# The last quarter of Q's second block is stacked by selection matmuls instead of through DRAM

## The chip, the cores and the metric

The kernel runs on the 8 cores of one Trainium2 chip, each core with its own program copy and no exchange between them: core c works on batch element c // 4 and delivers the 256 tokens of its quarter. The metric is device microseconds of the slowest core, the median of several runs. One execution was taken by the profiler on all 8 cores.

## The reference

Two cross-attention layers on x (2 x 1024 x 256), 16 heads of 16 columns. The first attends to a context of 77 rows; the second is self-attention over the 1024 rows, cross-attention over 77, and an MLP.

```python
# layer 0, queries = x, keys = values = ctx_1024 (2 x 77 x 256)
Q = queries @ Wq + bq
K = keys @ Wk + bk
V = values @ Wv + bv
scores = jnp.einsum('hbqd,hbkd->hbqk', Qh, Kh) * scale
attn = jax.nn.softmax(scores, axis=-1)
out = jnp.einsum('hbqk,hbkd->hbqd', attn, Vh)
x = merged(out) + queries
...
# layer 1: x = x + self-attention(layernorm(x)); x = x + cross-attention(layernorm(x), ctx)
# x = x + gelu(layernorm(x) @ w1.T + b1) @ w2.T + b2
```

The change lies in layer 0, in the way its Q gets into the layout of the scores.

## The kernel before

**Tiles and layout.** Layer 0 runs over all 1024 tokens in two blocks of 512 (`NB`, `BLK`). Q is computed transposed, 128 columns (8 heads) by 512 tokens: `("q0", tb, mc)`, with tb the block and mc the column half. ScalarE writes the rounded upper part into `parts` (L761), VectorE the remainder (L865). For the scores these are stacked: `QK[tb]` holds for each of 8 head pairs a 128 x 512 tile, with the high, low and high part of both heads in fixed partitions, so that one matmul gives the product at nearly full precision.

**Two ways of stacking.** A step `("rq0", n)` does one pair, n from 0 to 7 in block 0 and 8 to 15 in block 1: two matmuls with a selection matrix `sel` (L599) into one bank of PSUM, which ScalarE (even n, L782) or VectorE (odd n, L869) copies to `QK`. In the kernel before, 12 of the 16 pairs go that way. The last four (block 1, heads 8 to 15) are written to DRAM by three DMAs (`("store", "q0", 1, 1)`, L473) and read back into the four tiles by two (`("load", "q0", 1, 1)`, L461). Because that load leaves some partitions of the four tiles untouched, GpSimd sets them to zero at the start (the entry `"QK1"` of `zeroing`).

**Units.** Layer 0 is 8 units u of four heads and 512 tokens: units 0 to 3 are block 0, 4 to 7 block 1. In the loop of `make_plan` unit u holds:

- `s0` u, 0 to 3: four score matmuls (L683), each followed by an exponential on ScalarE (L835) through three banks;
- `pv0` u-1: the values' matmuls of the unit before (L718), whose sums ScalarE copies to `pvT` (L848);
- `max0` u+3, tiles 0 to 3: scores in the other direction, two matmuls each (L625), for the row maxima, which VectorE reduces (L917). They need the stacked pairs of unit u+3;
- `rows0` u+2: the maxima of two units ahead, transposed (L650), copied (L925) and sent by SP into `QK` (L494);
- `out0` u-1: transposes of the values' sums (L654), divided on VectorE (L934, L940).

The maxima of unit 6 (`LATE0`) all stand behind the scores of unit 3; they are the first that read the last four pairs. Those of unit 7 stand in unit 4.

**What sets the order.** `PLAN` is one list, written by hand, which every engine's program walks through, each taking its own steps. All engines but PE's weight loads work in this order. Side results (`max0`, `rows0`, `out0`, `rq0` among them) take the four banks of a ring (`RING`) in turn, so that a step waits until the reader of the fourth step before it is done. SP issues its DMAs in the list's order too, and a wait of SP holds up all behind it.

**After layer 0** come the projections `q1`, `k1`, `v1`, the second layer's score units `s1` (L679) with their values, and the rest on the core's 256 tokens.

Of the kernel before, what the change touches and what calls it, by code (L numbers as in the profile page):

```python
# [15 lines left out]
FP32 = mybir.dt.float32  # L16
# [6 lines left out]
BATCH, SEQ, DIM = 2, 1024, 256  # L23
# [9 lines left out]
KC = DIM // P  # L33
# [5 lines left out]
TPB = BLK // P  # L39
NT = SEQ // P  # L40
OT = OWN // P
QUAD = 4
NQUAD = HEADS // QUAD
PAIRS = HEADS // 2
# [27 lines left out]
def make_plan():  # L72

    def maxes0(u, tiles):
        return [("max0", u, v) for v in tiles] if u < UNITS0 else []

    def halves(tb, js):  # L90
        return [("half1", tb, j) for j in js]


    plan = [("warm", "start", 8), ("k0", 0), ("warm", "q0", 3), ("q0", 0, 0), ("k0", 1), ("rk0", 0)]
    plan += [("rq0", 0), ("rq0", 1), ("q0", 0, 1), ("rq0", 2), ("rq0", 3)]
    plan += maxes0(0, range(3)) + [("rk0", 1)] + maxes0(0, range(3, 4)) + [("q0", 1, 0), ("rows0", 0)]
    plan += maxes0(1, range(3)) + [("v0",)] + maxes0(1, range(3, 4)) + [("rq0", n) for n in range(4, PAIRS)]
    plan += [("rows0", 1)] + maxes0(2, range(TPB)) + [("q0", 1, 1)]
    last = UNITS0 - 1
    for u in range(UNITS0):  # L100

        between = 0 if u + 3 == LATE0 else 2
        plan += [("s0", u, 0)] + maxes0(u + 3, range(between)) + [("s0", u, 1)]
        plan += [("rq0", PAIRS + n) for n in {0: (0, 1), 1: ()}.get(u, ())]
        plan += [("store", "q0", 1, 1)] if u == 0 else [("pv0", u - 1)]
        plan += [("s0", u, 2), ("s0", u, 3)] + ([("t1", 0, 0), ("t1", 0, 1)] if u == last else [])
        plan += ([("rows0", u + 2)] if u + 2 < UNITS0 else []) + maxes0(u + 3, range(between, TPB))

        plan += [("x1", u - 2)] if u >= 2 and u != last - 2 else []
        plan += [("stats", 0, 0, TPB)] if u == last - 2 else []  # L110
        plan += [("out0", u - 1)] if u else []
        plan += [("rq0", PAIRS + n) for n in {0: (2, 3)}.get(u, ())]
        plan += {1: [("load", "q0", 1, 1)], 4: [("x1", 3)], 5: [("rstd", 0, 0, TPB), ("ones", 0)], 6: [("norm", 0, 0, TPB)]}.get(u, [])

    plan += [("x1", last - 1), ("pv0", last), ("q1", 0), ("k1", 0, 0), ("out0", last), ("x1", last), ("stats", 0, TPB, NT)]
    plan += [("rq1", 0), ("q1", 1), ("rk1", 0, 0), ("rk1", 0, 1), ("rstd", 0, TPB, NT)] + halves(0, (0, 1))
    plan += [("norm", 0, TPB, NT), ("ones", 1), ("k1", 0, 1), ("v1", 0), ("rq1", 1), ("rk1", 0, 2), ("store", "k1", 0, 1)]
    plan += halves(0, (2, 3, 4)) + [("t1", 1, 0), ("t1", 1, 1), ("v1", 1), ("rk1", 0, 3), ("v1", 2), ("k1", 1, 0)]

    plan += halves(0, (5, 6, 7)) + [("load", "k1", 0, 1), ("v1", 3), ("rk1", 1, 0), ("rk1", 1, 1)] + halves(1, (0, 1, 2))  # L120
    plan += [("k1", 1, 1)] + halves(1, (3,)) + [("store", "k1", 1, 1), ("rk1", 1, 2), ("rk1", 1, 3)] + halves(1, (4, 5, 6, 7))
    plan += [("least1",)]
    maxes = [("max1", m // MAXES1, m % MAXES1) for m in range(MAXES1, NQUAD * MAXES1)]
    plan += [("v1", 4), ("v1", 5), ("v1", 6), ("rows1", 0), ("load", "k1", 1, 1)] + maxes[0:LEAD1]
    more = {0: [("v1", 7)], 1: [("rq1", 2)], 2: [("rq1", 3)], **{5 + n: [("fetch", "late", n)] for n in range(5)},
            11: [("fetch", "w1", 0)], 12: [("fetch", "w1", 1)], 13: [("fetch", "w2")], 21: [("split1", 0)], 22: [("split1", 1)],
            25: [("v2",)], 26: [("k2", 0)], 27: [("k2", 1)], 28: [("mask", 0), ("split2", 0)], 29: [("mask", 1), ("split2", 1)]}
    for t in range(UNITS1 + 1):
        g, kt = divmod(t, KT)
        if t < UNITS1:  # L130
            plan += [("s1", t, 0)] + maxes[LEAD1 + t:LEAD1 + t + 1] + [("s1", t, 1)]
        if t:
            plan += [("pv1", t - 1)]
        if kt == KT - LEAD1 + 1 and g + 1 < NQUAD:
            plan += [("rows1", g + 1)]
        if kt == 1 and g:
            plan += [("out1", g - 1)]
        plan += more.get(t, [])
    plan += [("warm", "out1", 3), ("out1", NQUAD - 1), ("warm", "ta1", 3)]
    plan += [("ta1", c) for c in range(KC)] + [("warm", "o1", 3)]  # L140
    for n, name in ((1, "o1"), (2, "o2")):
        for i in range(OT):
            plan += [(name, i), ("stats", n, i, i + 1), ("rstd", n, i, i + 1)]
        plan += [("norm", n, 0, OT)] + ([("gelu",)] if n == 2 else [("split2", 2), ("split2", 3)])
        plan += [("bvec", f) for f in range(FC // 2 * (n - 1), FC // 2 * n)]
        plan += [("warm", f"t{n + 1}", 8)] + [(f"t{n + 1}", c) for c in range(KC)] + [("warm", f"t{n + 1}b", 4)]
        if n == 1:

            steps = [(g, i) for g in range(NQUAD) for i in range(OT)]
            plan += [("q2", 0), ("q2", 1)]  # L150
            for m in range(len(steps) + LAG2):
                plan += [("s2", *steps[m])] if m < len(steps) else []
                plan += [("tp2", *steps[m - LAG2])] if m >= LAG2 else []
                plan += [("pv2", 0)] if m == LAG2 + len(steps) // 2 + 1 else []
            plan += [("pv2", 1), ("out2", 0), ("warm", "out2", 2), ("out2", 1)]
            plan += [("warm", "ta2", 3)] + [("ta2", c) for c in range(KC)] + [("warm", "o2", 3)]
    plan += [("up", f) for f in range(FC)] + [("down", i) for i in range(OT)]
    return plan
# [54 lines left out]

def xattn_kernel(nc, d_first, d_second, d_xT, d_sel, d_wv0, d_x, d_saw, d_late, d_rows, d_w1, d_w2, d_out):
    rows_of = {name: nc.dram_tensor(f"{name}_rows", [HEADS, BANDS * HD, n], FP32).ap()
               for name, n in (("q0", SEQ), ("k1", SEQ))}
    ctx = ExitStack()
    with ctx:
        def sb(name, shape, dt=FP32):
# [28 lines left out]
        QK = [sb(f"QK{n}", [P, PAIRS, BLK], F32R) for n in range(NB)]  # L248
# [31 lines left out]
        rstd = sb("rstd", [P, NT])  # L280
# [18 lines left out]
        high_ready = sem("high_ready")  # L299
        stored = [sem(f"stored{n}") for n in range(CHUNKS)]  # L300
        loaded = {}
        for piece in ("q0_1_1", "k1_0_1", "k1_1_1", "ones_0", "ones_1"):
            loaded[piece] = sem(f"loaded_{piece}")
        least_ready = sem("least_ready")
        mp_high, mp_ready = sem("mp_high"), sem("mp_ready")
# [92 lines left out]
        def zeroing():  # L398

            def denominators(values):  # L400

                return [(values[..., HD:VCOLS], 0.0), (values[..., HD:HD + 1], 1.0)]

            return {
                "Vst0": denominators(Vst0[0:CTX]), "ones2": [(ones2[:, :], 1.0), (nexp[:, :], -0.5)],
                "QK1": [(QK[1][:, PAIRS // KC:, :].bitcast(FP32), 0.0)],
                "Vst1": denominators(Vst1[:, :, :]), "Vst2": denominators(Vst2[0:CTX]),
            }

# [17 lines left out]
        def _(sp):  # L427
# [23 lines left out]
            def load(w):  # L451
                _load, name, tb, mc = w
                rows = rows_of[name][mc * NHEAD:(mc + 1) * NHEAD, :, tb * BLK:(tb + 1) * BLK].rearrange("(n s) r t -> s r n t", s=2)
                sp.wait_ge(*stored_by(w[1:]))
                if name == "q0":
                    sp.wait_ge(pool_zeroed, ZEROED["QK1"])
                else:
                    sp.wait_ge(st_done, (tb + 1) * NQUAD * QUAD)
                for s in range(2):
                    dst = QK[tb][s * HALF:s * HALF + BANDS * HD, mc * PAIRS // KC:(mc + 1) * PAIRS // KC, :]  # L460
                    sp.dma_start(dst.bitcast(FP32), rows[s]).then_inc(loaded[f"{name}_{tb}_{mc}"], 16)  # L461

            for w in PLAN:
# [21 lines left out]
                elif kind in ROWS:  # L485
# [4 lines left out]
                    n = PARTS * pairs * tiles  # L490
# [22 lines left out]
        def _(pe):  # L513
# [17 lines left out]
            def side(w):  # L531
# [83 lines left out]
                if kind == "max0":  # L615

                    pair, t0 = w[1] % NQUAD * 2, w[1] // NQUAD * TPB
                    pe.wait_ge(*READ["rk0", pair // (PAIRS // KC)])
                    if t0 == 0 or pair < PAIRS // KC:
                        for n in range(2):  # L620
                            pe.wait_ge(*READ["rq0", t0 // TPB * PAIRS + pair + n])
                    else:
                        pe.wait_ge(loaded[f"q0_{t0 // TPB}_{pair // (PAIRS // KC)}"], 16 * 2)
                    for n in range(2):
                        ins = mm(ps[:, 2 * n * CTX:2 * (n + 1) * CTX], QK[t0 // TPB][:, pair + n, out],  # L625
                                 Kc[:, 2 * (pair + n) * CTX:2 * (pair + n + 1) * CTX], start=True, stop=True)
                    return ins
# [509 lines left out]
```

## Time and profile before

| | us |
|---|---|
| median of 3 runs (range) | 206.2 (205.51 to 207.24) |
| the profiled execution, own time | 205.37 |
| its span, slowest core (core 1) | 203.3 |
| spans of all 8 cores | 198.0 to 203.3 |
| PE busy on core 1 | 182.0 of 203.3 |
| VectorE, ScalarE, GpSimd busy | 112.5, 105.4, 43.8 |

The span runs from the first to the last instruction of a core. The page of the profile, the chain of waits and the groups are those of the slowest core, core 1, unless another is named. "PEclk" or the granted clock is the share of TensorE's full speed (2.4 GHz) that it was given: 1.00 or 0.50 at any moment. In the rows by stretch stand its length, the busy time (and count of instructions) of PE, PEld (weight loads), DVE, ACT and POOL, then PEclk, the DMA engines' share and GB/s. A group's idle time is that of the engine just before it; a name in brackets behind `<-` is what ended it.

### The profile page before, as it was taken

To read this page: it belongs to the slowest core of one execution; us is meant where nothing else is said; L and a number is where in the kernel's file an instruction comes from. 1 tells how busy PE (TensorE), PEld (TensorE's weight loads), DVE (VectorE), ACT (ScalarE), POOL (GpSimd) and SP (SyncE) were. 2 spreads that over 40 slices of the span, in tenths; PEclk is the share of its full clock that TensorE was granted. 3 is DMA by queue.
4 is the path that set the end of the run, shared out by engine and by line. 5 is a ranking of instruction groups with operands and counts; after the bars stand their busy time and mean duration, and the time that the engine had idled before them with its cause. 6 is when DMAs were issued, how large, how long until landed. Compare 5 with 4: busy or idle time off the path is not lost.

```text
span 203.3 us, 3412 instructions; the slowest of 8 cores (198.0 to 203.3 us)
## 1 busy us (share of the span) xinstructions
PE 182.0 (90%) x1088; PEld 108.3 (53%) x1088; DVE 112.5 (55%) x233; ACT 105.4 (52%) x195; POOL 43.8 (22%) x96
## 2 busy tenths in 40 slices
PE   7179999996997999887799999999998998899994
PEld 3036665545433667545464454443443766557894
DVE  4033696664666395575956777750141549636660
ACT  2006425773787558432278776768783027640530
POOL 8300111142334120001001000019390290003100
PEclk9759999997899999999999999999999999999999
DMA  5895001472000004533800650540000000000001
GB/s 155 171 374 210 0 6 15 146 135 34 5 11 7 0 3 129 140 58 139 152 6 2 160 206 3 171 142 2 3 0 0 3 0 0 0 3 0 0 3 52
DMA packets 8735, 13.45 MB, mean 66 GB/s; under 512 B 560, under 2 KB 4848, under 8 KB 8720
## 3 DMA queue, kind: packets, MB, share of 16 engines
q1 hardware_dynamic: 8720, 13.25, 23.9%
q8 instruction: 10, 0.16, 0.4%
q14 instruction: 5, 0.04, 0.1%
HBM read 10.39 MB, written 2.62 MB: 64 GB/s over the span
## 4 chain that ended last, share of the span: by engine, by line
PE 64%; DVE 10%; ACT 4%; DMA 3%; issue 2%; SPq 1%; ACTq 0%; DVEq 0%
PE PV L718 12%; PE PS L679 9%; PE PS L642 6%; PE PS L518 6%; PE PS L523 5%; PE PS L729 4%; DVE na L916 4%; DMA QK<-q_rows 3%; PE PS L654 3%; PE PS L580 3%; PE PS L587 3%; PE PS L599 3%; PE PS L625 2%; PE PS L528 2%; PE PS L683 2%
## 5 line engine op out<-in xcount | busy, mean ns | idle before, releaser
L837 ACT ACTIVATE prob<-PS 128x512 f32<-128x512 f32 x64 | 36.5, 598 | 15.6 <-PE PS L679 13.6
L916 DVE TENSOR_REDUCE na<-PS 128x1 f32<-128x1024 f32 x24 | 28.9, 1223 | 10.9 <-PE PS L642 10.9
L718 PE MATMUL PV<-prob,Vst 128*32 128x256 f32 (+2 forms) x352 | 31.2, 430 | 1.3 <-DVE prob L890 0.9
L679 PE MATMUL PS<-Qh,QK 128*128 128x512 f32 x64 | 26.2, 443 | 0.0
L1054 POOL CAST mp<-na 128x8 fp32r<-128x8 f32 (+1 forms) x24 | 4.5, 188 | 97.1 <-issue 45.9
L642 PE MATMUL PS<-QK,Qh 128*128 128x512 f32 x64 | 21.8, 424 | 3.9 <-DVE na L916 2.3
L835 ACT ACTIVATE prob<-PS 77x512 f32<-77x512 f32 x32 | 17.5, 589 | 6.3 <-PE PS L683 5.8
L761 ACT ACTIVATE parts<-PS,first 128x512 fp32r<-128x512 f32 (+2 forms) x12 | 7.0, 592 | 26.3 <-PE PS L518 26.3
L599 PE MATMUL PS<-parts,sel 128*128 128x512 f32 (+2 forms) x72 | 17.2, 366 | 0.8 <-DVE parts L865 0.8
L642 PEld LDWEIGHTS PS<-QK,Qh 128*128 128x128 f32 x64 | 11.4, 188 | 10.4 <-DVE na L916 5.3
L718 PEld LDWEIGHTS PV<-prob,Vst 128*32 128x32 f32 (+1 forms) x352 | 7.3, 108 | 16.6 <-issue 10.7
L865 DVE SCALAR_TENSOR_TENSOR parts<-PS,first,parts 128x512 fp32r<-128x512 f32 (+2 forms) x12 | 7.5, 629 | 15.6 <-ACT parts L761 15.5
L679 PEld LDWEIGHTS PS<-Qh,QK 128*128 128x128 f32 x64 | 11.1, 188 | 9.1 <-issue 4.9
L729 PE MATMUL PS<-quiet 128*128 128x512 bf16 x52 | 14.8, 415 | 1.2 <-DVE quiet L948 1.2
L917 DVE TENSOR_REDUCE na<-PS 128x4 f32<-128x308 f32 x32 | 13.5, 468 | 2.5 <-PE PS L625 2.4
L518 PE MATMUL PS<-xT,second 128*128 128x512 f32 x16 | 9.3, 712 | 5.6 <-DMA xT<-in_xT 5.6
L599 PEld LDWEIGHTS PS<-parts,sel 128*128 128x128 f32 x72 | 11.0, 189 | 4.8 <-issue 1.7
L683 PE MATMUL PS<-QK,Kc 128*77 128x512 f32 x32 | 12.4, 449 | 0.3 <-DMA QK<-mrow 0.3
L625 PE MATMUL PS<-Kc,QK 128*128 128x154 f32 x64 | 10.6, 294 | 1.9 <-DMA QK<-q_rows 1.7
L934 DVE RECIPROCAL rden<-PS 128x16 f32<-128x16 f32 (+1 forms) x14 | 3.3, 237 | 15.8 <-PE PS L654 15.5
L1032 POOL TENSOR_TENSOR rstd<-var,nexp 128x1 f32<-128x1 f32 (+1 forms) x6 | 4.3, 711 | 35.7 <-DVE var L994 35.7
L625 PEld LDWEIGHTS PS<-Kc,QK 128*128 128x128 f32 x64 | 9.4, 203 | 4.5 <-issue 2.4
(96 smaller groups left out, 277.6 us busy)
## 6 DMA issues: line engine op xcount, KB each, us to landing
k_rows<-parts SPq DMA_DIRECT2D x6, 256.0 KB
QK<-k_rows SPq DMA_DIRECT2D x4, 384.0 KB, 5.2
late<-in_late SPq DMA_DIRECT2D x5, 256.0 KB, 4.5
xT<-in_xT SPq DMA_DIRECT2D x2, 512.0 KB, 10.2
X<-in_x SPq DMA_DIRECT2D x2, 512.0 KB, 10.1
xT<-in_w SPq DMA_DIRECT2D x2, 512.0 KB, 5.0
normedT<-in_w SPq DMA_DIRECT2D x1, 1024.0 KB, 9.5
w_sa<-in_saw SPq DMA_DIRECT2D x1, 768.0 KB, 11.7
```

The costliest lines, as they stand in the source:

```text
L518: ins = mm(out, weight[:, k, columns], src[:, k, tokens], start=(k == 0), stop=(k == KC - 1))
L599: ins = mm(ps[:, j * count:(j + 1) * count], sel[:, first_pair + j, which, :], parts[:, n % CHUNKS, part, 0:count], start=(part == 0), sto ...
L625: ins = mm(ps[:, 2 * n * CTX:2 * (n + 1) * CTX], QK[t0 // TPB][:, pair + n, out], Kc[:, 2 * (pair + n) * CTX:2 * (pair + n + 1) * CTX], st ...
L642: ins = mm(ps[:, n * BLK:(n + 1) * BLK], Qh1[:, h % 2, pair, i * P:(i + 1) * P], QK[tb][:, pair, :], start=True, stop=True)
L679: return mm(ps.rearrange("p (s t) -> p s t", s=2), QK[kt // TPB][:, pair, kt % TPB * P:(kt % TPB + 1) * P], Qh1[:, :, pair, :], start=True ...
L683: return mm(ps[0:CTX, :], Kc[:, head * CTX:(head + 1) * CTX], QK[tb][:, head // 2, :], start=True, stop=True)
L718: ins = mm(out, weight, moving, start=(kt == 0), stop=(k != 1 or kt == KT - 1))
L729: mm(ST[:, SBANKS - 1, :], quiet[:, 0:P], quiet[:, :], start=True, stop=True)
L835: ins = act_fn(prob0[0:CTX, u % 2, n, :], ps[0:CTX, :], ACT.Exp, scale=SCALE)
L837: ins = act_fn(prob1[:, u % 2, 2 * n:2 * n + 2, :].rearrange("p h t -> p (h t)"), ps, ACT.Exp, scale=SCALE)
L916: return vec.tensor_reduce(dst[:, h % 2, h // 2, i:i + 1], ps, AX.X, ALU.max, negate=True)
L917: return vec.tensor_reduce(na[0][:, u % 2, :, :, i].rearrange("p s n -> p n s"), ps[:, 0:QUAD * CTX].rearrange("p (n s c) -> p n s c", n=2 ...
```

## The change

The store and the load of Q's last quarter go, with their DRAM tensor, their semaphore and GpSimd's zeroing of the four tiles. In their place stand four more `rq0` steps: pairs 12 and 13 at the end of unit 1, pairs 14 and 15 at the end of unit 2. The maxima of units 6 and 7 wait for the copies of these pairs instead of for the load.

```diff
         plan += [("rq0", PAIRS + n) for n in {0: (0, 1), 1: ()}.get(u, ())]
-        plan += [("store", "q0", 1, 1)] if u == 0 else [("pv0", u - 1)]
+        plan += [("pv0", u - 1)] if u else []
...
         plan += [("out0", u - 1)] if u else []
-        plan += [("rq0", PAIRS + n) for n in {0: (2, 3)}.get(u, ())]
-        plan += {1: [("load", "q0", 1, 1)], 4: [("x1", 3)], 5: [("rstd", 0, 0, TPB), ("ones", 0)], 6: [("norm", 0, 0, TPB)]}.get(u, [])
+        plan += [("rq0", PAIRS + n) for n in {0: (2, 3), 1: (4, 5), 2: (6, 7)}.get(u, ())]
+        plan += {4: [("x1", 3)], 5: [("rstd", 0, 0, TPB), ("ones", 0)], 6: [("norm", 0, 0, TPB)]}.get(u, [])
...
-                "QK1": [(QK[1][:, PAIRS // KC:, :].bitcast(FP32), 0.0)],
...
-                    if t0 == 0 or pair < PAIRS // KC:
-                        for n in range(2):
-                            pe.wait_ge(*READ["rq0", t0 // TPB * PAIRS + pair + n])
-                    else:
-                        pe.wait_ge(loaded[f"q0_{t0 // TPB}_{pair // (PAIRS // KC)}"], 16 * 2)
+                    for n in range(2):
+                        pe.wait_ge(*READ["rq0", t0 // TPB * PAIRS + pair + n])
```

On PE, from the last two scores of unit 1 to the last two of unit 2. Line numbers of the changed kernel are seven or four lower (L683 is L676, L625 is L618, L718 is L711, L650 is L643, L654 is L647, L599 is L595). Before:

```order
L683 MATMUL PS<-QK,Kc 77x512 x2
L650 MATMUL PS<-second,mp 32x128
L625 MATMUL PS<-Kc,QK 128x154 x4
L654 MATMUL PS<-second,pvT 128x128 x4
L683 MATMUL PS<-QK,Kc 77x512
L625 MATMUL PS<-Kc,QK 128x154 x4
L683 MATMUL PS<-QK,Kc 77x512
L718 MATMUL PV<-prob,Vst 32x512 x4
L683 MATMUL PS<-QK,Kc 77x512 x2
```

Now, with the two pairs of unit 1:

```order
L676 MATMUL PS<-QK,Kc 77x512 x2
L643 MATMUL PS<-second,mp 32x128
L618 MATMUL PS<-Kc,QK 128x154 x4
L647 MATMUL PS<-second,pvT 128x128 x4
L595 MATMUL PS<-parts,sel 128x512 x4
L676 MATMUL PS<-QK,Kc 77x512
L618 MATMUL PS<-Kc,QK 128x154 x4
L676 MATMUL PS<-QK,Kc 77x512
L711 MATMUL PV<-prob,Vst 32x512 x4
L676 MATMUL PS<-QK,Kc 77x512 x2
```

Four selection matmuls stand behind the transposes of unit 1; the same four-matmul row stands behind those of unit 2.

On VectorE, the end of unit 1 and the start of unit 2 (na are the maxima, rden and A the division). Before:

```order
L925 CAST mrow<-PS 32x128
L917 TENSOR_REDUCE na<-PS 128x2x2 x2
L934 RECIPROCAL rden<-PS 128x16
L940 TENSOR_TENSOR A<-PS,rden 128x4x64
L917 TENSOR_REDUCE na<-PS 128x2x2 x2
```

Now:

```order
L918 CAST mrow<-PS 32x128
L910 TENSOR_REDUCE na<-PS 128x2x2 x2
L927 RECIPROCAL rden<-PS 128x16
L933 TENSOR_TENSOR A<-PS,rden 128x4x64
L862 CAST QK<-PS 128x512
L910 TENSOR_REDUCE na<-PS 128x2x2 x2
```

The copy of pair 13 comes ahead of the maxima that unit 2 begins with; the copy of pair 12 stands on ScalarE, ahead of unit 2's exponentials.

On SP, behind the input loads (mrow are the maxima sent by `rows0`). Before:

```order
L494 DMA QK<-mrow 2x8x128 x4
L473 DMA q_rows<-parts 8x16x512 x3
L494 DMA QK<-mrow 2x8x128 x4
L461 DMA QK<-q_rows 48x4x512 x2
L494 DMA QK<-mrow 2x8x128 x8
L482 DMA QK<-ones 2x4x512 x4
```

Now:

```order
L490 DMA QK<-mrow 2x8x128 x16
L478 DMA QK<-ones 2x4x512 x4
```

Five DMAs are gone, and the sixteen small ones stand in one run.

## Rows read from the trace of the kernel before

**Rows 1.** The page: granted TensorE clock in 40 slices, in tenths.

```profile
PEclk9759999997899999999999999999999999999999
```

**Rows 2.** Span and mean granted clock of single cores.

```profile
core 1: 203.3 us, clock 0.975
...
core 3: 201.6 us, clock 0.975
```

**Rows 3.** The chain of waits, core 1: start us, us, what.

```profile
35.74 1.01 PE PS L599 x4
...
41.57 6.41 DMA QK<-q_rows
...
103.76 0.67 PE PS L599 x4
```

**Rows 4.** Core 1, timeline of PE: two waits for a DMA.

```profile
40.51 0.42 PE L683 MATMUL PS<-QK,Kc 128*77 128x512 f32 x1 [0.30 <-DMA QK<-mrow]
...
48.11 1.38 PE L625 MATMUL PS<-Kc,QK 128*128 128x154 f32 x8 [1.74 <-DMA QK<-q_rows]
```

**Rows 5.** Waits on cores 2 and 4: total us, times, longest.

```profile
PE PS L625 <- DMA QK<-q_rows: 1.2, 1, 1.2
...
PE PS L625 <- DMA QK<-q_rows: 2.2, 1, 2.2
```

**Rows 6.** Core 1, stretches of units 0 to 4, busy time by engine.

```profile
31.84:36.59 4.75, 4.46 (x23) 3.08 (x22) 3.21 (x7) 3.48 (x7) 0.60 (x4) 1.00 0.21 48
36.59:40.51 3.92, 3.62 (x27) 2.06 (x25) 2.19 (x6) 3.08 (x6) 0.78 (x4) 1.00 0.41 147
40.51:43.95 3.44, 3.44 (x26) 2.06 (x26) 2.29 (x8) 2.46 (x5) 1.51 (x5) 1.00 0.51 115
43.95:50.00 6.05, 4.31 (x28) 2.61 (x26) 2.77 (x9) 2.93 (x6) 1.51 (x5) 0.90 0.51 77
50.00:54.40 4.40, 4.40 (x27) 2.76 (x26) 2.37 (x7) 2.39 (x5) 1.51 (x5) 0.75 0.01 2
```

**Rows 7.** Core 1, one microsecond after the wait, columns as Rows 6.

```profile
49.00:50.00 1.00, 1.00 (x7) 1.00 (x7) 1.00 (x4) 0.00 (x0) 0.00 (x0) 0.50 0.00 0
```

**Rows 8.** Core 3, timeline of PE: units 3, 4, 5 and the wait.

```profile
42.85 0.70 PE L683 MATMUL PS<-QK,Kc 128*77 128x512 f32 x2
...
46.94 1.09 PE L625 MATMUL PS<-Kc,QK 128*128 128x154 f32 x8 [1.66 <-DMA QK<-q_rows]
...
48.41 0.47 PE L683 MATMUL PS<-QK,Kc 128*77 128x512 f32 x1
...
51.85 0.72 PE L683 MATMUL PS<-QK,Kc 128*77 128x512 f32 x2
```

**Rows 9.** Core 1, 33.5 to 62 us, groups by shape: busy, mean ns.

```profile
L599 PE MATMUL PS<-parts,sel 128*128 128x512 f32 x8 | 2.5, 420 | 0.3 <-DVE parts L865 0.3
...
L869 DVE CAST QK<-PS 128x512 fp32r<-128x512 f32 x2 | 1.4, 692 | 0.4 <-PE PS L599 0.3
...
L782 ACT ACTIVATE QK<-PS 128x512 fp32r<-128x512 f32 x2 | 1.2, 598 | 0.2 <-PE PS L599 0.2
```

**Rows 10.** Core 0, timeline of PE: its wait for the load.

```profile
42.84 1.96 PE L625 MATMUL PS<-Kc,QK 128*128 128x154 f32 x8 [1.79 <-DMA QK<-q_rows]
```

**Rows 11.** Core 0, the microsecond after 52 us, columns as Rows 6.

```profile
52.00:53.00 1.00, 1.00 (x7) 0.27 (x9) 0.78 (x3) 0.43 (x1) 0.68 (x4) 0.50 0.07 16
```

**Rows 12.** Core 3, the microsecond after 97 us, columns as Rows 6.

```profile
97.00:98.00 1.00, 1.00 (x4) 0.51 (x3) 1.00 (x2) 0.48 (x1) 0.00 (x0) 0.50 1.04 172
```

**Rows 13.** Core 3, then core 1, timeline of PE, first s1 and first pv1.

```profile
96.86 0.63 PE L679 MATMUL PS<-Qh,QK 128*128 128x512 f32 x1
...
101.39 0.64 PE L718 MATMUL PV<-prob,Vst 128*32 128x256 f32 x8
...
99.40 0.40 PE L679 MATMUL PS<-Qh,QK 128*128 128x512 f32 x1
...
103.12 0.64 PE L718 MATMUL PV<-prob,Vst 128*32 128x256 f32 x8
```

More of the change, by code:

```diff
@@ L215, in xattn_kernel @@
     rows_of = {name: nc.dram_tensor(f"{name}_rows", [HEADS, BANDS * HD, n], FP32).ap()
-               for name, n in (("q0", SEQ), ("k1", SEQ))}
+               for name, n in (("k1", SEQ),)}
     ctx = ExitStack()
@@ L301, in xattn_kernel @@
         loaded = {}
-        for piece in ("q0_1_1", "k1_0_1", "k1_1_1", "ones_0", "ones_1"):
+        for piece in ("k1_0_1", "k1_1_1", "ones_0", "ones_1"):
             loaded[piece] = sem(f"loaded_{piece}")
@@ L454, in load @@
                 sp.wait_ge(*stored_by(w[1:]))
-                if name == "q0":
-                    sp.wait_ge(pool_zeroed, ZEROED["QK1"])
-                else:
-                    sp.wait_ge(st_done, (tb + 1) * NQUAD * QUAD)
+                sp.wait_ge(st_done, (tb + 1) * NQUAD * QUAD)
                 for s in range(2):
@@ L618, in side @@
                     pe.wait_ge(*READ["rk0", pair // (PAIRS // KC)])
-                    if t0 == 0 or pair < PAIRS // KC:
-                        for n in range(2):
-                            pe.wait_ge(*READ["rq0", t0 // TPB * PAIRS + pair + n])
-                    else:
-                        pe.wait_ge(loaded[f"q0_{t0 // TPB}_{pair // (PAIRS // KC)}"], 16 * 2)
+                    for n in range(2):
+                        pe.wait_ge(*READ["rq0", t0 // TPB * PAIRS + pair + n])
                     for n in range(2):
```

## The prediction

> **What bounds the kernel now.** I began with the granted clock over the whole span: after the start it stands at full speed everywhere but in one dip, the tenth and eleventh slices, 45.7 to 55.9 us [rows 1]. The slowest core is core 1 with 203.3 us [rows 2]; its execution took 205.37 us, so 2.07 us lie outside the span. The chain of waits is next. Through most of layer 0 it walks along PE; the one long exception is a DMA of 6.41 us, the load of Q's last quarter [rows 3]. The waits of PE say what that costs: 1.74 us of idle PE on core 1 [rows 4], and on the other cores between 1.2 us (core 2) and 2.2 us (core 4) [rows 5]. All eight cores have this wait, so it isn't core 1's accident. Last I cut core 1's span at the first score matmul of each unit [rows 6]. The reader is to see there that in units 1 and 2 PE is busy for 3.62 of 3.92 us and 3.44 of 3.44 us, while VectorE has 2.2 to 2.3 us of work and ScalarE 2.5 to 3.1. So PE is the bound of the units that get the new matmuls, and every microsecond of them counts.
>
> **What goes: the wait.** The maxima of unit 6 start when the load lands. In the changed kernel the pairs that they read are stacked more than a unit ahead. The 1.74 us go [rows 4]. What is next late there? The step ahead of them on PE is the transpose of unit 5's maxima, which runs just before the wait and depends on none of this; behind them, the scores of unit 4 need row DMAs sent one unit earlier. I see nothing else that would hold PE.
>
> **What goes: the slow clock behind it.** In the microsecond after 49 us core 1's clock is 0.50, the lower level of 1.2 GHz, with PE busy throughout [rows 7]; the engine had stood still just before. Core 3 had the same wait (1.66 us), yet kept the full clock, so it shows what the units cost without the dip [rows 8]: unit 3 took 48.41 - 42.85 = 5.56 us, 3.90 without the wait, and unit 4 took 51.85 - 48.41 = 3.44. On core 1 unit 3 without its wait is 6.05 - 1.74 = 4.31, and unit 4 is 4.40 [rows 6]. The dip costs core 1 (4.31 - 3.90) + (4.40 - 3.44) = 0.41 + 0.96 = 1.37 us. With the wait gone I count it as gained: in unit 2, dense with PE work, the clock stayed at 1.00 [rows 6].
>
> **What goes: the traffic.** Unit 2 begins with 0.30 us of waiting for the small DMA of its maxima [rows 4]. SP sends that one right behind the three stores of Q's quarter, which are now gone. I count 0.2 us, between 0 and 0.3. GpSimd's zeroing lies at the very start of its program, long before its next step; it is worth nothing, and were it on the path it could only be a gain.
>
> **What comes.** Four more pairs, each two selection matmuls of 128 x 512. In unit 0 four such matmuls take 1.01 us of the chain in an unbroken row [rows 3]. Eight are 2.02 us, half in unit 1, half in unit 2, all on PE's path. From above, the busy time of the eight in units 0 and 1 bounds it, 2.5 us, which counts their overlap with neighbours too [rows 9]; from below, 2.02 less the 0.30 us of idle PE that unit 1 had, 1.7 us. I take 2.02, since the row is the same instruction at the same clock. Two copies of 0.69 us go to VectorE and two of 0.60 to ScalarE [rows 9]. One of each falls into each unit, whose length grows to some 4.5 us: VectorE has 2.29 + 0.69 = 2.98 us of work in unit 2, ScalarE 2.46 + 0.60 = 3.06 [rows 6]. The copy of pair 13 stands ahead of unit 2's maxima on VectorE; behind it wait two maxima and, through the ring of four banks, PE. PE meanwhile does a score and two maxima, and the bank it needs next is one whose reader ran before the copy. So I count the copies as hidden; without that cover they are 2 x 0.69 + 2 x 0.60 = 2.58 us.
>
> The Trainium skill, page "TensorE: Matmul & The Clock Gate", section "Back-to-back issue gap", speaks of about 131 ns for a matmul of 512 columns in a sustained stream with its weight loads. By that, eight would be an estimated 1.05 us and the sum below -2.26; the row in this trace has 253 ns, and I go by the row.
>
> **The sum.** -1.74 - 1.37 - 0.20 + 2.02 = -1.29 us. By units: units 1 to 4 go from 3.92 + 3.44 + 6.05 + 4.40 = 17.81 us to about 4.73 + 4.45 + 3.90 + 3.44 = 16.52. The profiled execution's 205.37 would become 204.08. It lies under all three timed runs (205.51 to 207.24), so I put the difference to their median: 206.2 - 1.3 = 204.9 us.
>
> **Rivals.** *First, no more than the matmuls are worth.* A selection matmul may cost less than its row says. The ones with 256 columns take 0.67 us for four [rows 3]; at that, eight are 1.34, the sum is -1.97 and the time 204.2. Against it: half the columns at two thirds of the price. Chance 0.05.
>
> *Second, a longer dip goes with the wait.* On core 0 the wait ended at 42.84 us [rows 10] and the clock was still at 0.50 in the microsecond after 52 us [rows 11]. A run whose slowest core has the long dip loses more, and the median lies 0.83 us above the profiled run. If that is why, the gain is 1.29 + 0.83 = 2.1 us and the time 204.1. Against it: even with its long dip core 0 isn't the slowest core; core 1 is [rows 2]. Chance 0.17.
>
> *Third, the dip only moves.* Core 3, which kept its clock here, lost it after 97 us [rows 12], where PE waits in short pieces for VectorE. From the first score of the second layer to its first values it took 101.39 - 96.86 = 4.53 us, core 1 took 103.12 - 99.40 = 3.72 [rows 13]: 0.81 us. One core of eight had it there. If the slowest core gets it, 0.81 of the gain is given back: 206.2 - 0.5 = 205.7. Chance 0.13.
>
> *Fourth, slower: the ring stalls on the copies.* PE takes the four banks in turn, and a late copy on VectorE or ScalarE holds the fifth step. If PE waited for all four copies, 2.58 us come on top: +1.29, 207.5 us. It decides once VectorE is a full ring behind PE, which its 2.98 us of work in 4.5 speak against. The Trainium skill, page "Trainium Kernel Development and Optimization", section "Best Practices", warns of this: packing matmuls better speeds the products, not the emptying of PSUM. Chance 0.06.
>
> *Fifth, the change doesn't do what it says.* Something other than the load holds the maxima of unit 6 for as long, so 2.02 - 0.20 = 1.8 us are added and nothing gained: 208.0. The wait's releaser is named on all eight cores as this DMA. Chance 0.04.
>
> **How the numbers follow.** My forecast has 0.55: 204.9 us, by its bounds (1.7 to 2.5 for the matmuls, 0 to 0.3 for the traffic) 204.5 to 205.6. Low end of the range: 203.8, a little under the first and second rival, since medians of three runs differ by some tenths. High end: 206.3, beyond the third. The fourth and fifth stay outside with 0.10. A measurement here can tell about 1%, 2.06 us, from no change. The second rival reaches that in about half of its cases, the first too, and the forecast's lower tail adds some: faster 0.20. The fifth and the upper part of the fourth give slower 0.06. Between: 0.74.
>
> **What would show it.** Right: no wait of PE for a DMA between units 3 and 4, clock 1.00 through units 3 and 4, these at about 3.9 and 3.4 us, units 1 and 2 about 0.8 and 1.0 longer. Wrong: a wait of PE for VectorE or ScalarE right behind the new pairs (fourth), an unchanged gap ahead of unit 6's maxima with another releaser (fifth), or a new dip of the clock near 95 to 100 us on the slowest core (third). The prediction is wrong too if units 1 and 2 grow by much more or less than 2 us together.

## The result and the profile after

| | before | changed |
|---|---|---|
| median of 20 runs each, us | 206.75 | 204.23 |
| lowest to highest, us | 205.51 to 223.33 | 202.71 to 206.67 |
| the profiled execution, own time, us | 205.37 | 205.25 |
| its slowest core | core 1, 203.3 | core 7, 203.0 |

The ratio is 0.9881 [0.986, 0.9903], about 2.46 us of 206.75; two runs of before over 222 us and one of the changed kernel of 206.67 us are left out of it as disturbed. A second set of runs of the same two kernels, among the experiments below, gave 0.99 [0.9843, 0.9956], 2.07 us. The sum of the prediction was 1.29 us.

The two profiled executions differ by 0.12 us, so their totals show nothing of this. The granted clock on the page of the changed kernel (its slowest core, 40 slices) shows what else differs.

```profile
PEclk9856999999999999999699999999999999999999
```

The dip of [rows 1] at slices 10 and 11 is gone, and a new one stands at slice 20; the start is slower as well. The spans show how far core 7 is from core 1.

```profile
core 1: 197.8 us, clock 1.000
...
core 7: 203.0 us, clock 0.966
```

Core 1 has 197.8 us where [rows 2] have 203.3, but spans also hold the start: core 7's first unit begins at 32.72 us, core 1's at 28.10. The change has to be read from the first score of a unit to that of a later one. Core 1, stretches of units 0 to 4, columns as in [rows 6]:

```profile
28.10:32.84 4.74, 4.44 (x23) 3.07 (x22) 3.22 (x7) 3.48 (x7) 0.61 (x4) 1.00 0.00 1
32.84:37.39 4.55, 4.55 (x31) 2.74 (x30) 2.81 (x8) 3.53 (x7) 0.90 (x5) 1.00 0.03 6
37.39:41.85 4.46, 4.46 (x30) 2.88 (x29) 3.23 (x9) 3.17 (x7) 1.67 (x7) 1.00 0.01 3
41.85:45.44 3.59, 3.59 (x27) 2.03 (x25) 1.99 (x6) 2.98 (x6) 1.23 (x4) 1.00 0.04 9
45.44:48.89 3.45, 3.45 (x29) 2.10 (x27) 2.56 (x8) 2.40 (x5) 1.51 (x5) 1.00 0.03 7
```

From unit 1 on PE is busy for the whole of each stretch, the clock is 1.00 in all five, and units 1 to 4 take 4.55 + 4.46 + 3.59 + 3.45 = 16.05 us; before they took 17.81 [rows 6], 1.76 us more. All eight cores agree with this: from the first score of unit 0 to that of unit 7 they take 26.70 to 26.74 us. Before, core 1 took 28.48, core 3 (no dip there) 26.99, core 0 (the long dip) 31.44, the mean of the eight 28.68. So from unit 0 to unit 7 core 1 gains 1.78 us and the mean core 1.97.

The timeline of PE on core 1 at the place of the old wait (start us, us, line, operation):

```profile
40.84 1.17 PE L595 MATMUL PS<-parts,sel 128*128 128x512 f32 x4
...
43.93 0.27 PE L643 MATMUL PS<-second,mp 128*32 128x128 f32 x1
43.95 1.14 PE L618 MATMUL PS<-Kc,QK 128*128 128x154 f32 x8
45.02 0.66 PE L647 MATMUL PS<-second,pvT 128*128 128x128 f32 x4
45.44 0.48 PE L676 MATMUL PS<-QK,Kc 128*77 128x512 f32 x1
```

L618 are the maxima of unit 6, which waited at L625 in [rows 4]. They start 0.02 us after the start of the transpose ahead of them, with nothing in brackets. Where PE still waits for a DMA at all, on core 7, is the start:

```profile
PE PS L514 <- DMA xT<-in_xT: 3.7, 1, 3.7
```

The chain of waits on core 7 walks along PE where [rows 3] had 6.41 us of a DMA (start us, us, what):

```profile
36.62 1.01 PE PS L595 x4
...
41.07 1.11 PE PS L595 x4
...
45.73 0.93 PE PS L595 x4
...
48.85 0.89 PE PS L618 x8
```

The first L595 row is the one of unit 0 that was there before; the other two are the new eight matmuls, 1.11 + 0.93 = 2.04 us in the chain. That is close to the 2.02 of the sum; what the eight really cost is measured below. The last row is unit 6's maxima, with no DMA ahead of them.

The new dip, core 7, two stretches of one microsecond, columns as in [rows 12]:

```profile
98.00:99.00 1.00, 1.00 (x3) 0.80 (x3) 1.00 (x1) 0.00 (x0) 0.00 (x0) 0.50 0.67 160
...
100.00:101.00 1.00, 1.00 (x4) 0.67 (x3) 0.94 (x2) 0.32 (x2) 0.00 (x0) 0.50 1.01 166
```

Three of the eight cores have this dip somewhere between 92 and 101 us (0, 6 and 7); one had it before (core 3, [rows 12]). It costs each of the three 0.6 to 0.8 us between unit 7 and the last score of the second layer. Ahead of it PE stands still three times in short order, waiting for VectorE's maxima of the second layer (core 7, timeline of PE):

```profile
95.74 0.70 PE L635 MATMUL PS<-QK,Qh 128*128 128x512 f32 x2 [0.90 <-DVE na L909]
96.87 0.70 PE L635 MATMUL PS<-QK,Qh 128*128 128x512 f32 x2 [0.43 <-DVE na L909]
98.00 1.19 PE L635 MATMUL PS<-QK,Qh 128*128 128x512 f32 x2 [0.43 <-DVE na L909]
```

All eight cores have these three waits at this length, and so have all eight of the kernel before. They alone don't decide whether the clock falls.

### The profile page after: what moved, and what is told of

It reads as the page before. It is cut to its first block, busy times and chain, and to the rows that moved or that the text cites. A ratio compares the mean times of both kernels' runs of the same rounds, so it can differ in the third digit from the quotient of the medians.

```text
span 203.0 us, 3436 instructions; the slowest of 8 cores (197.3 to 203.0 us)
## 1 busy us (share of the span) xinstructions
PE 186.6 (92%) x1096; PEld 112.1 (55%) x1096; DVE 113.6 (56%) x235; ACT 106.6 (52%) x197; POOL 41.9 (21%) x94
## 4 chain that ended last, share of the span: by engine, by line
PE 69%; DVE 9%; ACT 5%; issue 2%; ACTq 0%; DVEq 0%
PE PV L711 12%; PE PS L672 9%; PE PS L635 7%; PE PS L514 6%; PE PS L519 5%; PE PS L722 4%; PE PS L595 4%; PE PS L647 3%; PE PS L676 3%; DVE na L909 3%; PE PS L576 3%; PE PS L583 3%; PE PS L618 3%; PE PS L524 2%; PE PS L655 2%
## 5 line engine op out<-in xcount | busy, mean ns | idle before, releaser
L711 PE MATMUL PV<-prob,Vst 128*32 128x256 f32 (+2 forms) x352 | 31.1, 429 | 1.3 <-DVE prob L883 0.9
L672 PE MATMUL PS<-Qh,QK 128*128 128x512 f32 x64 | 26.7, 451 | 0.0
L635 PE MATMUL PS<-QK,Qh 128*128 128x512 f32 x64 | 22.7, 439 | 3.7 <-DVE na L909 2.1
L595 PE MATMUL PS<-parts,sel 128*128 128x512 f32 (+2 forms) x80 | 21.2, 398 | 0.4 <-DVE parts L858 0.3
L754 ACT ACTIVATE parts<-PS,first 128x512 fp32r<-128x512 f32 (+2 forms) x12 | 7.1, 593 | 26.3 <-PE PS L514 26.2
L635 PEld LDWEIGHTS PS<-QK,Qh 128*128 128x128 f32 x64 | 11.9, 195 | 10.0 <-DVE na L909 4.7
L711 PEld LDWEIGHTS PV<-prob,Vst 128*32 128x32 f32 (+1 forms) x352 | 7.2, 108 | 16.4 <-issue 10.5
L595 PEld LDWEIGHTS PS<-parts,sel 128*128 128x128 f32 x80 | 13.6, 211 | 4.8 <-issue 1.7
L514 PE MATMUL PS<-xT,second 128*128 128x512 f32 x16 | 10.2, 770 | 3.7 <-DMA xT<-in_xT 3.7
L676 PE MATMUL PS<-QK,Kc 128*77 128x512 f32 x32 | 11.8, 430 | 0.0
L841 ACT ACTIVATE pvT<-PV 128x512 f32<-128x512 f32 (+1 forms) x14 | 7.5, 538 | 5.5 <-PE PV L711 5.5
L909 DVE TENSOR_REDUCE na_half<-PS 128x1 f32<-128x512 f32 x16 | 10.0, 680 | 0.4 <-PE PS L635 0.4
```

What stands on the lines that cost most here:

```text
L514: ins = mm(out, weight[:, k, columns], src[:, k, tokens], start=(k == 0), stop=(k == KC - 1))
L595: ins = mm(ps[:, j * count:(j + 1) * count], sel[:, first_pair + j, which, :], parts[:, n % CHUNKS, part, 0:count], start=(part == 0), sto ...
L635: ins = mm(ps[:, n * BLK:(n + 1) * BLK], Qh1[:, h % 2, pair, i * P:(i + 1) * P], QK[tb][:, pair, :], start=True, stop=True)
L672: return mm(ps.rearrange("p (s t) -> p s t", s=2), QK[kt // TPB][:, pair, kt % TPB * P:(kt % TPB + 1) * P], Qh1[:, :, pair, :], start=True ...
L676: return mm(ps[0:CTX, :], Kc[:, head * CTX:(head + 1) * CTX], QK[tb][:, head // 2, :], start=True, stop=True)
L711: ins = mm(out, weight, moving, start=(kt == 0), stop=(k != 1 or kt == KT - 1))
```

## The experiments

Kernels e1 to e4 ran beside 13 runs of the kernel before (median 207.04 us), e5 to e8 beside 10 (median 207.32). Unit lengths are from first score to first score, on the one execution that was profiled. The mean core and the slowest core are means of spans over a kernel's comparable executions: 19 of the changed kernel, ten of before beside e1 to e4 (these two were not run side by side), six of e1.

### e1_fill: the wait kept, PE kept busy in it

The kernel before, with seven matmuls on constant data ahead of the maxima of unit 6. They write the bank that these maxima take next, and nothing reads them.

```diff
-        plan += ([("rows0", u + 2)] if u + 2 < UNITS0 else []) + maxes0(u + 3, range(between, TPB))
+        plan += [("rows0", u + 2)] if u + 2 < UNITS0 else []
+        plan += [("fill", ("max0", LATE0, 0), 7)] if u + 3 == LATE0 else []
+        plan += maxes0(u + 3, range(between, TPB))
...
+                elif w[0] == "fill":
+                    for x in BEFORE[w[1]]:
+                        pe.wait_ge(*READ[x])
+                    for _n in range(w[2]):
+                        mm(PS[:, BANKS[w[1]][0], :], quiet[:, 0:P], quiet[:, :], start=True, stop=True)
```

> The kernel before with seven dummy matmuls (bf16, zeros, 512 columns) on PE just ahead of unit 6's maxima, so that PE works during the wait for the load; load, stores and all else stay. Theory A (the gain of the change is the wait plus the slow clock behind it, less the eight matmuls): the landing of the load, and so the start of unit 6's maxima, doesn't move, the dip of the clock behind it is gone, units 3 and 4 go from 6.05 and 4.40 us to about 5.6 and 3.45; ratio to the kernel before 0.992 (0.988 to 0.996). Theory B (the clock falls there whatever PE does, so its 1.4 us are not won by filling): ratio 0.998 to 1.002, and the dip is still there.

Measured: median 204.46 us, ratio 0.9883 [0.9841, 0.9924]. PE on core 1:

```profile
46.33 0.27 PE L652 MATMUL PS<-second,mp 128*32 128x128 f32 x1
46.44 1.67 PE L736 MATMUL PS<-quiet 128*128 128x512 bf16 x7
47.98 1.09 PE L627 MATMUL PS<-Kc,QK 128*128 128x154 f32 x8
49.05 0.65 PE L656 MATMUL PS<-second,pvT 128*128 128x128 f32 x4
49.46 0.47 PE L685 MATMUL PS<-QK,Kc 128*77 128x512 f32 x1
```

The maxima (L627) are still held until 47.98, 1.65 us behind the start of L652, so the time of the wait is still lost. That holds for the mean of the eight cores too: from the start of the transpose to that of the maxima it is 1.93 us here and 1.96 in the kernel before. On five cores PE still waits for the load behind the seven matmuls, 0.17 to 0.83 us; on the other three, core 1 among them, no wait is left behind them. Two stretches of the same core, columns as in [rows 7]:

```profile
47.00:48.00 1.00, 1.00 (x7) 0.34 (x4) 0.00 (x0) 0.57 (x2) 0.00 (x0) 1.00 0.05 7
49.00:50.00 1.00, 1.00 (x9) 0.91 (x9) 1.00 (x3) 0.00 (x0) 0.00 (x0) 1.00 0.02 6
```

The clock is 1.00 where [rows 7] have 0.50, and no core has a dip there, where seven of the eight had one before. On core 1 unit 3 takes 5.28 us instead of 6.05 and unit 4 3.45 instead of 4.40; from unit 0 to unit 7 the mean core takes 27.07 us instead of 28.68. Over the executions the mean core goes from 201.43 to 200.01 us, the slowest from 204.54 to 202.27. So the slow clock is a cost of its own, one that standing still on PE brings: filling the wait, which removes nothing, is worth 1.42 us on the mean core, near the 1.37 of the sum. Its ratio can't be told from that of the whole change, though on the mean core the change gains more (2.02 us, below).

### e2_no_pairs: what the eight matmuls and four copies cost

The changed kernel without pairs 12 to 15, so that units 6 and 7 get a zero Q. The core of the edit:

```diff
-        plan += [("rq0", PAIRS + n) for n in {0: (2, 3), 1: (4, 5), 2: (6, 7)}.get(u, ())]
+        plan += [("rq0", PAIRS + n) for n in {0: (2, 3)}.get(u, ())]
...
+                "QK1": [(QK[1][:, PAIRS // KC:, :].bitcast(FP32), 0.0)],
```

> The changed kernel without its last four pairs: the stacked tiles of block 1, heads 8 to 15, stay zero, so units 6 and 7 are computed from a zero Q; eight selection matmuls and four copies are left out, GpSimd's zeroing is back. Theory A (the eight matmuls lie on PE's path at their price): units 1 and 2 shrink from 4.55 and 4.46 to about 3.7 and 3.45 us, 1.9 us less, ratio to the kernel before 0.979. Theory B (they are mostly hidden, which is why more was gained than forecast): less than 1 us, ratio 0.984 or more.

Measured: 201.42 us, ratio 0.9752 [0.9709, 0.9795]. PE on core 2, the first score of units 1 to 5:

```profile
36.08 0.40 PE L680 MATMUL PS<-QK,Kc 128*77 128x512 f32 x1
...
39.45 0.47 PE L680 MATMUL PS<-QK,Kc 128*77 128x512 f32 x1
...
43.08 0.70 PE L680 MATMUL PS<-QK,Kc 128*77 128x512 f32 x2
...
46.74 0.47 PE L680 MATMUL PS<-QK,Kc 128*77 128x512 f32 x1
...
50.19 0.72 PE L680 MATMUL PS<-QK,Kc 128*77 128x512 f32 x2
```

Units 1 to 4 are 3.37, 3.63, 3.66 and 3.45 us here, and within 0.02 us of that on the other cores. From unit 0 to unit 7 it is 24.78 us, against 26.72 with the pairs: the eight matmuls and their copies cost 1.94 us, 0.08 less than the 2.02 of the sum. They lengthen unit 1 by 1.19 and unit 2 by 0.81 and take 0.08 from unit 3. Matmuls and copies together thus cost no more than the row gave for the matmuls alone, so the copies are hidden. The ratio lies under the expected 0.979. That no core of this kernel's profiled execution has the dip at 92 to 101 us, where the changed kernel has it on three, may be why; it isn't shown.

### e3_zero: GpSimd's zeroing put back

The changed kernel; the first matmul of pair 12 waits for the zeroing.

```diff
+                "QK1": [(QK[1][:, PAIRS // KC:, :].bitcast(FP32), 0.0)],
...
+                    if kind == "rq0" and w[1] == PAIRS + PAIRS // KC:
+                        pe.wait_ge(pool_zeroed, ZEROED["QK1"])
```

> The changed kernel with GpSimd's zeroing of the four tiles put back, 1.8 us at the start of its program. Theory A (the zeroing lies beside other work): as the changed kernel, ratio 0.988. Theory B (the part of the gain that the units don't show comes from the start, where GpSimd is now done earlier): ratio 0.991 to 0.992, and the first unit starts later on average.

Measured: 205.03 us, ratio 0.9905 [0.987, 0.994]. The interval overlaps that of the changed kernel, so the ratio alone decides nothing. The trace has no sign of the zeroing: from unit 0 to unit 7 26.70 to 26.74 us on all cores, as without it, and the first units begin at 26.3 to 31.9 us, where the changed kernel's begin at 26.8 to 32.7. It is worth nothing that these runs can tell.

### e4_half: two pairs by matmuls, two through DRAM

The changed kernel, with pairs 14 and 15 stored in unit 0 and loaded in unit 1 as before, at half the bytes. The core of the edit:

```diff
-        plan += [("pv0", u - 1)] if u else []
+        plan += [("store", "q0", 1, 1)] if u == 0 else [("pv0", u - 1)]
...
-        plan += [("rq0", PAIRS + n) for n in {0: (2, 3), 1: (4, 5), 2: (6, 7)}.get(u, ())]
-        plan += {4: [("x1", 3)], 5: [("rstd", 0, 0, TPB), ("ones", 0)], 6: [("norm", 0, 0, TPB)]}.get(u, [])
+        plan += [("rq0", PAIRS + n) for n in {0: (2, 3), 1: (4, 5)}.get(u, ())]
+        plan += {1: [("load", "q0", 1, 1)], 4: [("x1", 3)], 5: [("rstd", 0, 0, TPB), ("ones", 0)], 6: [("norm", 0, 0, TPB)]}.get(u, [])
```

> Pairs 12 and 13 by selection matmuls as in the changed kernel, pairs 14 and 15 by the old way through DRAM with half the bytes (their maxima are read a unit later, from unit 4 on). Theory A (a transfer that is not waited for is free, a pair costs PE about 0.5 us): unit 2 is back at 3.45 us, no wait of PE for the load, 1.0 us less than the changed kernel, ratio to the kernel before 0.983. Theory B (the load is still late, since SP issues it behind the maxima's DMAs and unit 4 now comes 2.5 us earlier): PE waits ahead of unit 7's maxima, the clock dips, ratio 0.988 or more.

Measured: 204.21 us, ratio 0.9859 [0.9814, 0.9905]. PE on core 4, its slowest:

```profile
42.09 0.40 PE L685 MATMUL PS<-QK,Kc 128*77 128x512 f32 x1
...
45.53 0.70 PE L685 MATMUL PS<-QK,Kc 128*77 128x512 f32 x2
...
47.68 0.27 PE L652 MATMUL PS<-second,mp 128*32 128x128 f32 x1
47.71 1.14 PE L627 MATMUL PS<-Kc,QK 128*128 128x154 f32 x8
...
49.19 0.47 PE L685 MATMUL PS<-QK,Kc 128*77 128x512 f32 x1
49.51 0.57 PE L627 MATMUL PS<-Kc,QK 128*128 128x154 f32 x4
```

Unit 2 is 3.44 us and unit 3 3.66. The maxima of unit 6 (L627 at 47.71) don't need the load here, as their pairs come by matmuls; those of unit 7 do, and they start at 49.51 without a wait. The DMAs of the DRAM copy of Q on core 4 (line, operation, count: ns min/median/max, first and last start us):

```profile
L475 SPq DMA_DIRECT2D q_rows<-parts x3: 502/542/574, 34.2 to 35.4; - x3
L462 SPq DMA_DIRECT2D QK<-q_rows x2: 347/390/433, 42.1 to 42.5; - x2
...
DMA to landing us min/median/max: 3.0/3.2/3.5
```

The load is issued at 42.1 to 42.5 us and has landed by 46.0, some 3.5 us before 49.51. From unit 0 to unit 7 it is 25.79 us, 0.93 less than the changed kernel, but the ratio gained less than that. Five of its eight cores, the slowest among them, had the dip at 92 to 101 us in the profiled execution, at 0.6 to 0.9 us each. Half of the quarter may thus go through DRAM at no cost to PE, as long as it lands before its maxima's turn.

### e5_hold: PE kept busy ahead of the second layer

The changed kernel, with matmuls on constant data in PE's waits for VectorE ahead of the first score of the second layer.

```diff
-    plan += [("v1", 4), ("v1", 5), ("v1", 6), ("rows1", 0), ("load", "k1", 1, 1)] + maxes[0:LEAD1]
+    plan += [("v1", 4), ("v1", 5), ("v1", 6), ("rows1", 0), ("load", "k1", 1, 1)] + maxes[0:2]
+    for m, n in ((2, 3), (3, 2), (4, 2)):
+        plan += [("hold", n), maxes[m]]
...
+                elif w[0] == "hold":
+                    pe.wait_ge(*READ["half1", 1, MAXES1 - 1])
+                    for _n in range(w[1]):
+                        mm(ST[:, SBANKS - 1, :], quiet[:, 0:P], quiet[:, :], start=True, stop=True)
```

> The changed kernel with dummy matmuls (three, two and two) in the short waits of PE for VectorE just ahead of the second layer's first score, where three of eight cores of the changed kernel's profiled execution fell to half clock. Theory A (that dip is now part of the changed kernel's time, since it falls on the slowest core in some executions): no core has a dip near 92 to 101 us, the cores hit before get 0.5 to 0.8 us back, ratio to the kernel before 0.985 (0.982 to 0.988). Theory B (the dip only rarely sits on the slowest core, or the dummies delay the maxima by as much): ratio 0.988 or more.

Measured: 203.40 us, ratio 0.9837 [0.9776, 0.9899]. PE on core 1:

```profile
94.50 0.61 PE L728 MATMUL PS<-quiet 128*128 128x512 bf16 x2
...
96.75 0.40 PE L674 MATMUL PS<-Qh,QK 128*128 128x512 f32 x1
...
100.47 0.64 PE L713 MATMUL PV<-prob,Vst 128*32 128x256 f32 x8
```

From the first score of the second layer to its first values it is 100.47 - 96.75 = 3.72 us, the undisturbed length of [rows 13], and all eight cores keep the clock there. The three waits of 0.90, 0.43 and 0.43 us are down to a single one of some 0.24. Counted over profiled executions: without these matmuls 13 of 32 cores of the changed kernel, e3, e4 and e8 have the dip; with them (e5 to e7) 0 of 24. The medians say less: the changed kernel, run again beside this one as e8, has an interval that overlaps.

### e6_half_hold and e7_half_hold_warm: what the findings are worth together

e6 is e4 with the edit of e5.

> Two pairs by selection matmuls and two through DRAM, as in the run of half the quarter, together with the dummies ahead of the second layer's first score. Theory A (the two gains add: 0.93 us of PE's path in unit 2, and the dips near 92 to 101 us, which five of eight cores had in that run): ratio to the kernel before 0.981 (0.978 to 0.985). Theory B (half the quarter through DRAM gives nothing in the slowest core): as the changed kernel with the dummies.

Measured: 203.15 us, ratio 0.9808 [0.9759, 0.9857], as expected. e7 adds one number: ten matmuls on constant data instead of three, while PE waits for x at the start.

```diff
-    plan = [("warm", "start", 8), ("k0", 0), ("warm", "q0", 3), ("q0", 0, 0), ("k0", 1), ("rk0", 0)]
+    plan = [("warm", "start", 8), ("k0", 0), ("warm", "q0", 10), ("q0", 0, 0), ("k0", 1), ("rk0", 0)]
```

> The run before with ten instead of three dummy matmuls where PE waits for x at the start, before Q's first product. Theory A (the slowest core is mostly the one whose clock falls to half during this wait, and keeping PE at work there keeps the clock): the low clock at 8 to 19 us shrinks on the late cores, ratio to the kernel before 0.972 (0.965 to 0.979). Theory B (the slowest core is late because its x comes late, and the clock there hardly matters): 0.980 to 0.983.

Measured: 201.98 us, ratio 0.9723 [0.9661, 0.9785], as expected. Its interval lies clear of those of the kernel before and of the changed kernel (e8). Two of its cores:

```profile
core 1: 196.7 us, clock 1.000
...
core 5: 199.9 us, clock 0.982
```

Seven of eight cores keep a clock of 0.998 or more, core 5 doesn't. The time at half clock, worked out as 2 x (1 - clock) x span, is 0.59 us on the mean core; in e6 it was 4.23, in the kernel before 9.32.

### e8_changed_again: the changed kernel once more

> The changed kernel as it is, on the same chip and beside the same runs of the kernel before, as the yardstick for the three others. Both theories: ratio 0.988 (0.986 to 0.990).

Measured: 205.35 us, ratio 0.99 [0.9843, 0.9956].

## Why the prediction was right, and where it was not

The time, 204.23 us, lies in the range and 0.7 us under the forecast, and the wait, the clock, the traffic and the matmuls each went the way that the prediction gave them. But the gain was almost twice the sum, and faster by over 1%, which had 0.20, is what came. That the time is off by no more than 0.7 us is partly luck: the forecast started from 206.2, the median of three runs of before, and twenty runs gave 206.75, so the low start hid 0.55 us of what the sum was short. Units 1 to 4, in us:

| | unit 1 | unit 2 | unit 3 | unit 4 | sum |
|---|---|---|---|---|---|
| before, core 1 [rows 6] | 3.92 | 3.44 | 6.05 | 4.40 | 17.81 |
| forecast | 4.73 | 4.45 | 3.90 | 3.44 | 16.52 |
| changed, core 1 | 4.55 | 4.46 | 3.59 | 3.45 | 16.05 |
| e2, without the pairs, core 0 | 3.36 | 3.65 | 3.67 | 3.45 | 14.13 |

**The wait** went, and nothing took its place: right. It was mis-sized, though. The profile counts idle time from the modelled end of the matmul ahead. That one, L650, has 0.27 us, and in the changed kernel the next matmul starts 0.02 to 0.03 us after its start. PE's real loss on core 3 was therefore some 1.66 + 0.27 - 0.03 = 1.90 us, not the 1.66 that I took from [rows 8]. Unit 3 without the wait is then 5.56 - 1.90 = 3.66, and e2 has 3.67 where I had 3.90: 0.23 us.

**The slow clock** went with it. e1, which keeps the load and the traffic, shows that it hangs on PE standing still. Not every such stop brings it: core 3 kept the clock through 1.66 us [rows 8]. Unit 4's 3.44 from [rows 8] was right to 0.01.

**The traffic** was worth more than 0.20, and more than its upper bound of 0.3: units 1 and 2 without the pairs take 3.36 + 3.65 = 7.01 us, before they took 7.36, so 0.35. What of it is the wait for the small DMA and what the idle PE of unit 1 isn't separated here.

**The eight matmuls** cost 1.94 (e2) against 2.02. The Trainium skill, page "TensorE: Matmul & The Clock Gate", section "Back-to-back issue gap", gives about 131 ns for 512 columns, weight loads included; the trace doesn't agree for these instructions, whose price is 1.94 / 8 = 0.24 us each. The row was the right source.

These account for core 1: 0.23 (wait) + 0.15 (traffic) + 0.08 (matmuls) = 0.46 of the 0.47 us between 16.52 and 16.05.

**The second rival** was true beside the forecast, not instead of it. Core 0's long dip went too, 31.44 to 26.70 us, and with it the mean of the eight gained 1.97 where core 1 gained 1.78. The argument against it, that core 0 wasn't the slowest core, looked at one execution, and the next one has its slowest core elsewhere. How often a long dip sits on the slowest core isn't shown.

**The third rival** was partly true as well: three cores instead of one have the dip at 92 to 101 us, the slowest among them. Its price of 0.81 us was that of [rows 13]; the changed kernel's cores pay 0.6 to 0.8. e5 shows that without PE's short waits for VectorE it doesn't come. Why the changed kernel meets it more often than the kernel before, whose waits there are as long, stays open; e1 and e2 have the same waits and the dip on no core.

**The fourth rival** was false. All that PE waited for on core 7 between 32 and 60 us stands in two rows (total us, times, longest):

```profile
PE PS L595 <- DVE parts L858: 0.3, 1, 0.3
PE PS L647 <- ACT pvT L841: 0.2, 1, 0.2
```

Neither is a copy of a pair, and the copies are hidden (e2). The Trainium skill, page "Trainium Kernel Development and Optimization", section "Best Practices", says that tiling TensorE speeds up the products but not the emptying of PSUM; no run here changes the tiling. What the trace shows is that the emptying had room: VectorE has 3.23 us of work in a unit 2 of 4.46 on core 1. **The fifth** was false: the maxima start with no wait.

**The step that failed** is the sum's size as a forecast for the whole kernel: -1.29 us against -2.46, or -2.07 in the second set. 0.47 of the 1.17 us between the first two are the three terms above: the wait 0.23 and the traffic 0.15 too small, the matmuls 0.08 too dear. Another 0.2 is the price of the clock, taken from core 1's dip of 1.37 us where core 0 had a longer one. By the executions recorded the mean core went from 201.43 to 199.41 us, 2.02, which the 1.97 of the units explains. The slowest core went from 204.54 to 201.86, 2.68. What the metric gained beyond the mean core, some 0.5 us, isn't settled. The time at half clock, worked out as for e7, fell by 4.0 us on the mean core (9.22 to 5.22) and by 5.2 on the slowest (14.69 to 9.46); at e1's rate (1.42 us gained for 9.22 - 5.56 = 3.66 us less at half clock) the 1.2 us more would be an estimated 0.5 us. But the slowest core lies 2.45 us above the mean in the runs of the changed kernel and 3.47 in the four comparable ones of e8, so it may as well be chance.

Where does the gain come from, then? The wait's 1.9 us pay for the matmuls' 1.94, and what is left is the clock and the traffic. Two comparisons from unit 0 to unit 7 bear this out: core 3, which had the wait but no dip, gained only 26.99 - 26.72 = 0.27 us, and the mean core, 28.68 before, is at 27.07 once the wait is filled (e1) and at 26.71 with the change.

## What to carry to other kernels

A short stop of TensorE, where it bounds a kernel, can cost well beyond its length, through the clock behind it (here 1.74 us and another 1.37); price both, and try filling the stop first, which took a few lines in e1. The wait itself is best read from the start of the instruction ahead to the start of the waiting one, against the same pair where it runs freely. The metric is the slowest of eight cores, so price a change on all eight and not on the one that was slowest once.

## What the runs showed of the hardware that was not expected

Seven matmuls that nobody reads, in a wait that stays, gave 0.9883 [0.9841, 0.9924], close to the ratio of the whole change. Ten instead of three during the wait for x took e6's 0.9808 to 0.9723, though the units of layer 0 took 25.8 us in both; the two intervals overlap a little, and the time at half clock, 4.23 against 0.59 us, is the clearer sign. Waits of 0.90, 0.43 and 0.43 us in short order had a dip behind them on 13 of 32 cores, and on none of 24 once they were filled, while a single stop of 1.66 us passed without one on core 3 of the kernel before. The time at half clock was 9.22 us on the mean core of the kernel before (ten executions) and 14.69 on its slowest: the core that ends last is one with more of it.
